# A three-stage mixture-of-experts model on one core: the second group's token ranking is moved into the expert blocks, ranked in bf16, and small waits and loads are moved

## The chip, the cores and the metric

The kernel runs on one core of a Trainium2 chip. The time is device microseconds for one launch, from start to end; smaller is better. The rows below come from one profiled execution of the kernel before.

TensorE (PE) does the matrix products and the transposes, VectorE (DVE) the elementwise work and the reductions, ScalarE (ACT) the table functions and copies, GpSimd (POOL) powers, a few elementwise passes and the indirect transfers, and SyncE (SP) issues the direct transfers. Each engine runs its own instructions strictly in the order of the program; semaphores tie the engines together.

## The reference, cut to what matters

2048 tokens (32 sequences of 64) of width 128 pass through four rounds of attention and feed-forward. The first feed-forward is a plain one. The three others are mixtures of eight experts, two of eight per token in the first two and the nearest of eight in the last:

```
x = x + tanh(g_xattn[i]) * attention_i(norm(x), ctx)
x = x + tanh(g_ffn[i])   * ffn_i(norm(x))          # i = 0 plain; i = 1, 2, 3 experts

# i = 1
tw, ti = top_k(softmax(t @ w_gate), 2); tw = tw / sum(tw)
out = sum over e of  weight_e(t) * (gelu(t @ w1[e] + b1[e]) @ w2[e] + b2[e])
# i = 2:  (silu(t @ wg[e]) * (t @ wu[e])) @ wd[e], two of eight
# i = 3:  (a * silu(g)) @ down_w[e], with the one nearest centroid
```

## The kernel before, in words

The tokens stay on the chip, transposed (width on the partitions). They are cut into four pairs of 512 tokens. Pairs 0 and 2 belong to stream 0, pairs 1 and 3 to stream 1; each stream has its own scratch tiles and PSUM banks. The program has three layers, l = 0, 1, 2. A layer is the attention (layer 0 holds both the plain round and the next attention), the routing, and then the expert stage.

**The woven part.** For every engine a generator per stream (lane_pe, lane_act, lane_dve, lane_pool) writes the instructions of that stream and gives up its turn at each `yield`. `weave` takes a step of stream 0, then one of stream 1, and so on. What stands between two yields is called a slot, and the order of each engine follows from the slots alone. Up to pair 1 the two streams stand at the same slot. After pair 1, stream 1 ranks the tokens of pairs 0 and 1 (group 0), which takes PREP = 2 slots, while stream 0 goes on with pair 2. So in the second half of a layer stream 1 trails by two slots. After pair 3 it ranks group 1 (pairs 2 and 3) in the same way.

**Routing.** route_dve (L1158 to L1189) copies the logits out of PSUM (L1164), takes the top two experts, writes the one-hot choices `pick` and the weights `wts`, waits for the skip path, and gives `route_done` from a one-column copy (L1188). PE waits for `route_done` of a stream ahead of that stream's next pair (rest_pe) and ahead of the expert stage.

**Ranking.** Each token needs its place within its expert's rows. prep_dve sums the choices into msum (L1209, or a copy L1211) and mred (L1212). prep_pe turns them into running counts: one product of msum with a triangle (L1197), seven with ones (L1199), and one of mred with ones (L1200), all in f32. prep_dve then rounds the experts' counts up to blocks (L1215 to L1221), forms the ranks rk (L1222, gives ranks_taken), the rows posi (L1227 to L1230) and the expert of each block, ebi (L1231 to L1234, gives prepared). POOL's dispatch (L1238) scatters the group's token rows to a DRAM buffer, 16 indirect transfers (8 in layer 2).

**Expert stage.** Each layer has 46, 46 and 30 blocks of 128 rows, group 0's first. moe_pe is a pipeline over blocks: take (transpose, L1554, copied by ACT in L1611), up (L1566, L1568), turn (transposes, L1590), down (L1580). moe_act does the activations (L1622, L1635), moe_dve the products (L1658 to L1665) and the weighted output (L1680), SP loads the blocks and stores the results. moe_pe first waits for both streams' route_done and for ranks_taken of both groups:

```
            pe.wait_ge(ranks_taken, NG * l + NG)
            pe.wait_ge(dma_w["moe"], 32 * (l + 1))
```

After the last block POOL gathers the results, and the next layer's pairs add them (L1314 on PE, L1321 on DVE).

**Norms.** For a norm PE forms mean (L315) and mean square (L326), DVE adds an epsilon (L395), POOL raises to the power -1/2 (L373), and PE spreads the result (L335). Where the attention has an output bias, norm_pool adds it to x in the same slot as the power (L377). PE also has filler products that write nothing of use (L298).

Of the kernel before, what the change touches and what calls it, by code (L numbers as in the profile page):

```python
# [13 lines left out]
P = 128  # L14
# [6 lines left out]
NE = 8  # L21
# [71 lines left out]
def build(nc, fin, iin, consts, vecs, weights, out):  # L93
# [13 lines left out]
    with ExitStack() as ctx:  # L107
# [44 lines left out]
        negones = sb("negones", [P, NE])  # L152
        neghalf = sb("neghalf", [P, 4])
        ones = sb("ones", [P, P])
        before = sb("before", [P, P])
# [27 lines left out]
        msum = sb("msum", [P, NE, GS])  # L183
# [181 lines left out]
        def norm_pool(s, c, kind, second=False, biased=None):  # L365
# [792 lines left out]
        def route_dve(s, c, l, p, kind, src, g, b=None):  # L1158
# [5 lines left out]
            link(c, dve.tensor_copy(s.lg[:, :, :].rearrange("p s e -> p (s e)"), s.OY[:, 0:PC * NE]))  # L1164
# [23 lines left out]
            dve.tensor_copy(s.small[:, 16:17], s.small[:, 0:1]).then_inc(*c.give("route_done"))  # L1188
# [3 lines left out]
        def prep_pe(s, c, l, g):  # L1192
            pe = nc.tensor
            pe.wait_ge(counted, NG * l + g + 1)
            pe.wait_ge(s.sems["route_done"], NG * l + g + 1)
            r3 = s.SB[:, 0:NE * GS].rearrange("p (e s) -> p e s", e=NE)
# [3 lines left out]
            pe.matmul(s.SA[:, 0:NE], ones[:, :], mred[:, :], start=True, stop=True).then_inc(ranked, 1)  # L1200
            yield
            yield

        def prep_dve(s, c, l, g):
# [3 lines left out]
            if p == 2:  # L1208
                link(c, dve.tensor_tensor(msum[:, :, :], of[:, 0], of[:, 1], ALU.add))  # L1209
            else:  # L1210
                link(c, dve.tensor_copy(msum[:, :, :], of[:, 0]))  # L1211
# [3 lines left out]
            link(c, dve.tensor_scalar(nbi[:, :], s.SA[:, 0:NE], float(P - 1), None, ALU.add))  # L1215
# [7 lines left out]
                                     scalar=float(P), in1=s.SB[:, 0:NE * GS].rearrange("p (e s) -> p e s", e=NE),  # L1223
                                     op0=ALU.mult, op1=ALU.add).then_inc(ranks_taken, 1)
            dve.wait_ge(ranks_taken, NG * l + g + 1)
# [108 lines left out]
        SINGLE, FF0, WIDE, PREP = 6, 1, 29, 2  # L1334
# [132 lines left out]
        def lane_pe(s, c, l):  # L1467
            for p in pairs_of(s):
                rest_pe(s, c, l, p)
                yield from (a1_pe, a2_pe, a3_pe)[l](s, c, p)  # L1470
                if p % 2 == 1:
                    yield from prep_pe(s, c, l, p // 2)

        def lane_act(s, c, l):
            for p in pairs_of(s):
                yield from (a1_act, a2_act, a3_act)[l](s, c, p)
                if p % 2 == 1:
                    yield from idle(PREP)

        def lane_dve(s, c, l):  # L1480
            for p in pairs_of(s):
                yield from (a1_dve, a2_dve, a3_dve)[l](s, c, p)
                if p % 2 == 1:
# [512 lines left out]
```

## Time and profile before

| | |
|---|---|
| median of three runs | 1429.22 us (1429.12 to 1431.84) |
| the profiled execution | 1419.15 us |
| its span, first to last instruction | 1417.2 us |
| mean granted clock of TensorE | 0.848 of full speed |
| PE busy | 1179.7 us (83%) |
| DVE, ACT, POOL busy | 609.2, 494.6, 368.6 us |

The profiled execution is 10 us under the median, and 1.95 us of it lie around the span. Layer 0's woven part runs from about 22 us to 374 us, its expert stage from 381 us; layer 1's expert stage starts at 984 us, layer 2's at 1328 us. PE is the busiest engine, but its time holds filler products and stretches at the lower clock.

In a row, the first number is the start in us from the start of the span and the second the time from the first start to the last end of the instructions taken together. "x14" is their count: an f32 product shows as two passes. The bracket is the idle time of that engine just before, and what ended it.

### The profile page before, as it was taken

The page shows a single profiled execution, that of the slowest core. Times are in us where ns is not written, and L with a number is a line of the kernel's source. Part 1 is how long each engine was busy: PE and PEld are TensorE (multiplying, and loading weights), DVE is VectorE, ACT ScalarE, POOL GpSimd, SP SyncE. Part 2 cuts the span into 40 slices and gives each one's busy share as a digit, 9 for nine tenths or more (in the row PEclk, how much of TensorE's full clock was granted, in tenths as well). Part 3 has the DMA queues.
Part 4 walks back from the last instruction along what each step waited for, and adds up shares of the span by engine and source line. Part 5 has one row for each costly group of instructions (what it writes and reads, how often), then busy time and mean ns, then how long its engine had stood idle before and what let it go on. Part 6 is the DMA issues. An engine that isn't in the chain of part 4 may idle for free. (4 is left out here: it accounts for less than half of the span.)

```text
span 1417.2 us, 23991 instructions
## 1 busy us (share of the span) xinstructions
PE 1179.7 (83%) x9200; PEld 851.6 (60%) x9200; DVE 609.2 (43%) x1423; ACT 494.6 (35%) x1175; POOL 368.6 (26%) x328
## 2 busy tenths in 40 slices
PE   5988978879679699789897879897796979899785
PEld 4656765656557476775565566465574745766553
DVE  3544454455424235652554674453231343445322
ACT  2533424434235244341242342142342433234241
POOL 2022042230320604521212141503205071241322
PEclk9987779987689899789696999987897985779697
DMA  9000000000322210000000000300212220010122
GB/s 340 3 1 1 2 2 15 7 25 2 110 69 56 60 35 16 16 1 1 1 2 6 5 9 6 142 16 8 62 55 60 75 76 5 0 31 1 36 73 63
DMA packets 54029, 52.87 MB, mean 37 GB/s; under 512 B 6816, under 2 KB 49312, under 8 KB 53024
## 3 DMA queue, kind: packets, MB, share of 16 engines
q1 hardware_dynamic: 48800, 40.85, 9.0%
q0 software_dynamic: 5120, 10.50, 2.4%
q8 instruction: 77, 1.26, 0.4%
q14 instruction: 32, 0.26, 0.1%
HBM read 34.02 MB, written 17.30 MB: 36 GB/s over the span
## 5 line engine op out<-in xcount | busy, mean ns | idle before, releaser
L373 POOL TENSOR_TENSOR small<-small,neghalf 128x4 f32<-128x4 f32 x56 | 56.8, 1023 | 518.1 <-DVE small L395 340.0
L1580 PEld LDWEIGHTS bank<-wmoe,otx 128*128 128x128 f32 x764 | 107.0, 198 | 84.0 <-issue 73.5
L660 DVE TENSOR_REDUCE mx<-bank 128x8 f32<-128x512 f32 x128 | 88.1, 688 | 156.7 <-PE bank L492 138.2
L1273 POOL DMA_INDIRECT yg<-ybuf,posi x80 | 76.4, 955 | 282.3 <-DMA ybuf<-otx 253.2
L1580 PE MATMUL bank<-wmoe,otx 128*128 x764 | 110.9, 284 | 29.6 <-issue 12.5
L577 ACT ACTIVATE probsT<-bank 128x512 f32<-128x512 f32 x128 | 73.7, 597 | 164.5 <-PE bank L504 147.4
L515 PEld LDWEIGHTS bank<-vblk,probsT 128*64 128x64 f32 x2048 | 81.3, 157 | 45.1 <-ACT probsT L577 25.5
L515 PE MATMUL bank<-vblk,probsT 128*64 128x18 f32 x2048 | 92.9, 228 | 14.8 <-ACT probsT L577 12.8
L504 PE MATMUL bank<-csb,probs 128*128 128x128 f32 x512 | 95.6, 328 | 11.2 <-ACT probs L581 9.5
L1247 POOL DMA_INDIRECT xbuf<-rows,posi x80 | 79.2, 990 | 89.3 <-DVE ebi L1234 35.0
L298 PE MATMUL bank<-warm_x,warm_w 128*128 128x224 bf16 x540 | 100.2, 290 | 0.3 <-issue 0.3
L1568 PE MATMUL bank<-wmoe,xTs 128*128 x152 | 90.7, 682 | 5.4 <-issue 2.7
L504 PEld LDWEIGHTS bank<-csb,probs 128*128 128x128 f32 x512 | 69.8, 167 | 34.0 <-issue 20.9
L492 PE MATMUL bank<-qx,qk 32*64 32x256 f32 x1024 | 83.7, 451 | 2.9 <-DVE probs L663 1.7
L663 DVE TENSOR_TENSOR probs<-bank,mx 128x512 f32<-128x512 f32 x128 | 82.8, 686 | 2.2
L581 ACT ACTIVATE probs<-probs 128x512 f32<-128x512 f32 x128 | 74.6, 623 | 16.0 <-DVE probs L663 15.9
L1635 ACT ACTIVATE otx<-bank,vsb 128x128 f32<-128x128 f32 x184 | 52.6, 368 | 76.9 <-PE bank L1590 48.0
L1566 PE MATMUL bank<-wmoe,xTs 128*128 x184 | 73.2, 523 | 1.9 <-issue 1.5
L354 ACT ACTIVATE probs<-bank 128x256 f32<-128x256 f32 x80 | 30.4, 387 | 123.8 <-PE bank L315 122.4
L1662 DVE TENSOR_TENSOR otx<-otx,bank 128x384 f32<-128x384 f32 x46 | 25.5, 554 | 94.8 <-ACT otx L1622 83.3
L1131 POOL TENSOR_TENSOR probs<-probs,mx 128x512 f32<-128x512 f32 x32 | 34.9, 1102 | 112.3 <-DVE mx L1045 112.2
L1590 PE MATMUL bank<-csb,otx 128*128 128x128 f32 x382 | 63.8, 280 | 0.0
(279 smaller groups left out, 2137.4 us busy)
## 6 DMA issues: line engine op xcount, KB each, us to landing
ybuf<-otx SPq DMA_DIRECT2D x122, 64.0 KB
xblk<-xbuf SPq DMA_DIRECT2D x26, 256.0 KB
wmoe<-in_w_moe SPq DMA_DIRECT2D x3, 2048.0 KB, 9.4
wmoe<-in_w_moe SPq DMA_DIRECT2D x1, 3072.0 KB, 11.2
xbuf<-otx SPq DMA_DIRECT2D x2, 1472.0 KB, 19.4
wmoe<-in_w_moe SPq DMA_DIRECT2D x1, 1536.0 KB, 14.5
xbuf<-rows,posi POOLq DMA_INDIRECT x80
yg<-ybuf,posi POOLq DMA_INDIRECT x80
```

The costliest lines, as they stand in the source:

```text
L298: nc.tensor.matmul(s.OY[:, 16 * VCOLS:], warm_w[:, :], warm_x[:, :], start=True, stop=True, skip_group_check=True)
L492: mm = pe.matmul((SA, SB)[g][b2 * SEQ:(b2 + 1) * SEQ, i * T:(i + 1) * T], qT[r, b * SEQ:(b + 1) * SEQ], s.k4[r, :, b, :], start=mask is No ...
L504: mm = pe.transpose(TP[:, b * P:(b + 1) * P], s.probs[:, k % 2, b * P:(b + 1) * P], C("ident"))
L515: mm = pe.matmul(OY[b2 * SEQ:(b2 + 1) * SEQ, at:at + VCOLS], s.probsT[:, k % 2, q:q + SEQ], s.vblk[:, BT * tile + 2 * i + b2, 2 * g + hp, ...
L577: a.activation(s.probsT[:, (k - 1) % 2, :], s.TP[:, :], ACT.Copy).then_inc(*c.give("probsT_taken"))
L581: a.activation(s.probs[:, k % 2, :], s.probs[:, k % 2, :], ACT.Exp).then_inc(*c.give("exped"))
L660: link(c, dve.tensor_reduce(s.mx[:, k % 2, :], s3, AX.X, ALU.max))
L663: dve.tensor_tensor(p3, s3, s.mx[:, k % 2, :].unsqueeze(2).to_broadcast([P, 8, SEQ]), ALU.subtract)\
L1247: nc.gpsimd.indirect_dma_start(xbuf[g].ap(), bass.IndirectOffsetOnAxis(ap=posi[g][:, k * GS + i:k * GS + i + 1], axis=0), rows[g][:, i, :] ...
L1273: nc.gpsimd.indirect_dma_start(yg[:, p % 2, k, i, :], None, ybuf[g].ap(), bass.IndirectOffsetOnAxis(ap=posi[g][:, j:j + 1], axis=0)).then_ ...
L1568: mm = pe.matmul(UP[2 * (na % 2)][:, :], x, wmoe[:, bass.ds(e * (4 * P), 4 * P)], start=True, stop=True)
L1580: mm = pe.matmul(YB[:, 0:P], aT[:, na % 3, ch * P:(ch + 1) * P], wmoe[:, bass.ds(e * (H * P) + at, P)], start=(ch == 0), stop=(ch == H - 1))
```

## The change

1. Group 1 is ranked inside the expert stage. PE writes prep_pe behind the first up product, DVE does the msum sum first, the ranks behind the product of block 0, and rows and experts of blocks behind the product of block 1. PE waits for ranks_taken only ahead of the turn of block 1, whose bank the ranking uses. Group 0 is ranked where it was, between pairs 1 and 3.
2. ones, before and msum are bf16. The product with mred becomes a 64-column product of msum with ones, and DVE reduces it afterwards.
3. route_done is given by the logits' copy, not by a copy of its own behind the skip path.
4. The bias of a norm is added one slot later.
5. PREP is 3: the ranking of group 0 has three slots (msum; ranks; rows), and stream 1 trails by three.
6. A one-column activation on a tile `tables` touches the GELU or SiLU table at the start of the expert stage, and the Exp table at its end.
7. In layer 0 DVE waits for the bias b2 in front of the first output instead of at the start of the stage.

```diff
@@ norm_pool
+            yield
             if biased is not None:
                 x, bias = biased
                 g.tensor_scalar(x, x, bias, None, ALU.add).then_inc(*c.give("x_biased"))
-            yield
@@ route_dve
-            link(c, dve.tensor_copy(s.lg[:, :, :].rearrange("p s e -> p (s e)"), s.OY[:, 0:PC * NE]))
+            dve.tensor_copy(s.lg[:, :, :].rearrange("p s e -> p (s e)"), s.OY[:, 0:PC * NE])\
+               .then_inc(*c.give("route_done"))
+            dve.wait_ge(*c.next("route_done"))
...
             dve.wait_ge(*c.next("skip_added"))
-            dve.tensor_copy(s.small[:, 16:17], s.small[:, 0:1]).then_inc(*c.give("route_done"))
             yield
@@ prep_pe
-            pe.matmul(s.SA[:, 0:NE], ones[:, :], mred[:, :], start=True, stop=True).then_inc(ranked, 1)
+            pe.matmul(bank[:, NE * GS:2 * NE * GS], ones[:, :], msum[:, :, :].rearrange("p e s -> p (e s)"), start=True,
+                      stop=True, skip_group_check=True).then_inc(ranked, 1)
@@ prep_dve
-            dve.tensor_reduce(mred[:, :], msum[:, :, :], AX.X, ALU.add).then_inc(counted, 1)
+            last.then_inc(counted, 1)
             yield
             dve.wait_ge(ranked, NG * l + g + 1)
+            link(c, dve.tensor_reduce(mred[:, :], bank[:, NE * GS:2 * NE * GS].rearrange("p (e s) -> p e s", e=NE), AX.X, ALU.add))
...
+            yield
             dve.wait_ge(ranks_taken, NG * l + g + 1)
@@
-        SINGLE, FF0, WIDE, PREP = 6, 1, 29, 2
+        SINGLE, FF0, PREP = 6, 1, 3
@@ moe_pe
-            pe.wait_ge(ranks_taken, NG * l + NG)
...
+                if n == 1:
+                    pe.wait_ge(ranks_taken, NG * l + NG)
...
+                if it == -1:
+                    prep_pe(l, NG - 1, AT[1])
@@ moe_act
+                if it == -2:
+                    a.activation(tables[:, :], tables[:, :], ACT.Gelu_apprx_tanh if l == 0 else ACT.Silu)
...
+            a.activation(tables[:, :], tables[:, :], ACT.Exp)
@@ moe_dve
-            if l == 0:
-                dve.wait_ge(dma_w["b2"], 16 * NE)
+            prep = prep_dve(c, l, NG - 1, AT[1])
+            next(prep)
...
+                next(prep, None)
+                if l == 0 and it == 2:
+                    dve.wait_ge(dma_w["b2"], 16 * NE)
```

The start of layer 0's expert stage on PE, before: the router products of pair 3 (L1080, L1088), the ranking, the first transposes of blocks.

```order
L1088 MATMUL bank<-vsb,xn 128x8 x4
L1197 MATMUL bank<-msum,before 128x64
L1199 MATMUL bank<-msum,ones 128x8x7
L1199 MATMUL bank<-msum,ones 128x8x6
L1199 MATMUL bank<-msum,ones 128x8x5
L1199 MATMUL bank<-msum,ones 128x8x4
L1199 MATMUL bank<-msum,ones 128x8x3
L1199 MATMUL bank<-msum,ones 128x8x2
L1199 MATMUL bank<-msum,ones 128x8
L1200 MATMUL bank<-mred,ones 128x8
L1554 MATMUL bank<-csb,xblk 128x128 x2
```

The same place now (L1089 is the router product, L1557 the transpose, L1571 the first up product).

```order
L1089 MATMUL bank<-vsb,xn 128x8 x4
L1557 MATMUL bank<-csb,xblk 128x128 x2
L1561 TENSOR_LOAD ebi
L1561 ISA x2
L1571 ISA
L1571 MATMUL bank<-wmoe,xTs 128x512
L1198 MATMUL bank<-msum,before 128x64
L1200 MATMUL bank<-msum,ones 128x8x7
L1200 MATMUL bank<-msum,ones 128x8x6
L1200 MATMUL bank<-msum,ones 128x8x5
```

The ranking's nine products stand behind the first up product now; their last (L1201, 128x64) is followed by the transpose of block 2.

On PE after pair 1 of layer 0, before: what follows the ranking of group 0. L326, L335, L448 and L449 belong to pair 2 in stream 0 until the second L315, which opens pair 3 in stream 1.

```order
L1200 MATMUL bank<-mred,ones 128x8
L326 MATMUL bank<-csb,probs 128x1 x4
L298 MATMUL bank<-warm_x,warm_w 128x224 x4
L335 MATMUL bank<-csb,small 128x128 x4
L315 MATMUL bank<-xs,csb 128x256 x2
L298 MATMUL bank<-warm_x,warm_w 128x224 x4
L448 MATMUL bank<-ctxs,w_early 128x256
L449 MATMUL bank<-un,w_early 128x512
```

And now.

```order
L1201 MATMUL bank<-msum,ones 128x64
L327 MATMUL bank<-csb,probs 128x1 x4
L299 MATMUL bank<-warm_x,warm_w 128x224 x4
L336 MATMUL bank<-csb,small 128x128 x4
L449 MATMUL bank<-ctxs,w_early 128x256
L450 MATMUL bank<-un,w_early 128x512
L451 MATMUL bank<-ctxs,w_early 128x256
L316 MATMUL bank<-xs,csb 128x256 x2
```

Stream 1's first norm (L316) stands one slot further back, behind stream 0's projections.

POOL at the start of layer 0, before: power and bias of stream 0, then of stream 1.

```order
L373 TENSOR_TENSOR small<-small,neghalf 128x4
L377 TENSOR_SCALAR xs<-xs,bog 128x512
L373 TENSOR_TENSOR small<-small,neghalf 128x4
L377 TENSOR_SCALAR xs<-xs,bog 128x512
L604 TENSOR_TENSOR qx<-qk,csb 128x4x256 x2
```

And now.

```order
L374 TENSOR_TENSOR small<-small,neghalf 128x4 x2
L379 TENSOR_SCALAR xs<-xs,bog 128x512 x2
L605 TENSOR_TENSOR qx<-qk,csb 128x4x256 x2
L374 TENSOR_TENSOR small<-small,neghalf 128x4 x4
L379 TENSOR_SCALAR xs<-xs,bog 128x512 x2
```

Both powers stand ahead of both biases.

## Rows read from the trace of the kernel before

**Rows 1.** Page, part 1 (engines) and part 4 (chain, by engine)

```profile
PE 1179.7 (83%) x9200; PEld 851.6 (60%) x9200; DVE 609.2 (43%) x1423; ACT 494.6 (35%) x1175; POOL 368.6 (26%) x328
PE 25%; issue 2%; DVE 2%; another core or an unknown queue 2%; ACT 1%; POOL 1%; DMA 0%; POOLq 0%; DVEq 0%
```

**Rows 2.** Timeline, end of layer 0's woven part: logits of both streams, ranking, first transpose

```profile
364.05 0.19 DVE L1164 COPY lg<-bank 128x32 f32<-128x32 f32 x1 [1.54 <-PE bank L1088]
...
371.87 0.19 DVE L1164 COPY lg<-bank 128x32 f32<-128x32 f32 x1 [2.65 <-PE bank L1088]
...
374.93 0.69 PE L1197 MATMUL bank<-msum,before 128*128 128x64 f32 x2 [3.10 <-DVE mred L1212]
...
375.41 3.10 PE L1199 MATMUL bank<-msum,ones 128*128 128x56 f32 x14
...
378.97 0.17 DVE L1215 TENSOR_SCALAR nbi<-bank 128x8 int32<-128x8 f32 x1 [4.10 <-PE bank L1200]
...
380.30 0.22 DVE L1222 SCALAR_TENSOR_TENSOR rk<-base,bank 128x64 f32<-128x64 f32 x1
...
380.99 0.45 PE L1554 MATMUL bank<-csb,xblk 128*128 128x128 f32 x1 [2.06 <-DVE rk L1222]
...
382.21 0.18 DVE L1234 TENSOR_SCALAR ebi<-ebf 128x23 int32<-128x23 f32 x1
```

**Rows 3.** Timeline, the same places of layer 1 (first two) and layer 2

```profile
974.85 0.19 DVE L1164 COPY lg<-bank 128x32 f32<-128x32 f32 x1 [2.66 <-PE bank L1088]
...
983.28 0.22 DVE L1222 SCALAR_TENSOR_TENSOR rk<-base,bank 128x64 f32<-128x64 f32 x1
...
1319.40 0.19 DVE L1164 COPY lg<-bank 128x32 f32<-128x32 f32 x1 [5.32 <-PE bank L1092]
...
1327.11 0.22 DVE L1222 SCALAR_TENSOR_TENSOR rk<-base,bank 128x64 f32<-128x64 f32 x1
```

**Rows 4.** Lines L1199 and L298: weight loads in f32 and bf16, ns min/median/max

```profile
L1199 PEld LDWEIGHTS bank<-msum,ones x84: 333/333/333, 192.8 to 1324.9; 128*128 128x128 f32 x84
L298 PEld LDWEIGHTS bank<-warm_x,warm_w x540: 95/98/291, 17.8 to 1305.5; 128*128 128x128 bf16 x180
```

**Rows 5.** Windows of PE: window, its length, busy (count), granted clock, DMA share, GB/s

```profile
372.00:381.00 9.00, 4.02 (x19) 0.50 0.46 66
```

**Rows 6.** Timeline, the filling of layer 0's expert pipeline

```profile
382.76 2.07 PE L1568 MATMUL bank<-wmoe,xTs 128*128 x2 [0.48 <-ACT xTs L1611]
...
386.95 1.28 ACT L1635 ACT_TABLE_LOAD   x1 [1.59 <-PE bank L1590]
...
389.70 0.30 PE L1554 MATMUL bank<-csb,xblk 128*128 128x128 f32 x1 [1.46 <-issue]
```

**Rows 7.** Timeline of PE and DVE after pair 1: layer 0 (first two), layer 1

```profile
189.94 2.04 PE L315 MATMUL bank<-xs,csb 128*128 128x256 f32 x4 [5.11 <-issue]
...
196.25 0.99 PE L326 MATMUL bank<-csb,probs 128*128 128x1 f32 x4
...
754.03 1.20 PE L315 MATMUL bank<-xs,csb 128*128 128x256 f32 x2
...
748.97 0.75 DVE L1321 SCALAR_TENSOR_TENSOR xs<-bank,tg,xs 128x512 f32<-128x512 f32 x1 [1.17 <-PE bank L1314]
```

**Rows 8.** Timeline of POOL and PE, first norm of layer 0

```profile
23.46 1.57 POOL L377 TENSOR_SCALAR xs<-xs,bog 128x512 f32<-128x512 f32 x1
25.02 1.03 POOL L373 TENSOR_TENSOR small<-small,neghalf 128x4 f32<-128x4 f32 x1
26.10 0.65 PE L335 MATMUL bank<-csb,small 128*128 128x128 f32 x4 [1.95 <-POOL small L373]
```

**Rows 9.** Chain of waits, first softmax of layer 2's attention: start, us, what

```profile
1152.16 1.28 ACT L581
```

**Rows 10.** Windows by stage, both halves of layer 2's woven part (columns: all five engines, clock)

```profile
1130.00:1230.00 100.00, 83.07 (x744) 59.68 (x743) 38.60 (x93) 32.18 (x63) 40.38 (x34) 0.74 0.11 41
1230.00:1328.00 98.00, 83.74 (x783) 63.69 (x781) 44.67 (x121) 31.07 (x62) 26.78 (x22) 0.78 0.04 12
```

More of the change, by code:

```diff
@@ L152, in build @@
         negones = sb("negones", [P, NE])
+        tables = sb("tables", [P, 1])
         neghalf = sb("neghalf", [P, 4])
-        ones = sb("ones", [P, P])
-        before = sb("before", [P, P])
+        ones = sb("ones", [P, P], BF16)
+        before = sb("before", [P, P], BF16)
         upto = sb("upto", [P, NE, NE])
@@ L182, in build @@
         ebi = [sb(f"ebi{g}", [P, NBMAX], I32) for g in range(NG)]
-        msum = sb("msum", [P, NE, GS])
+        msum = sb("msum", [P, NE, GS], BF16)
         mred = sb("mred", [P, NE])
@@ L1187, in route_dve, with prep_pe @@
             dve.wait_ge(*c.next("skip_added"))
-            dve.tensor_copy(s.small[:, 16:17], s.small[:, 0:1]).then_inc(*c.give("route_done"))
             yield
-        def prep_pe(s, c, l, g):
+        def prep_pe(l, g, bank):
             pe = nc.tensor
             pe.wait_ge(counted, NG * l + g + 1)
-            pe.wait_ge(s.sems["route_done"], NG * l + g + 1)
-            r3 = s.SB[:, 0:NE * GS].rearrange("p (e s) -> p e s", e=NE)
+            r3 = bank[:, 0:NE * GS].rearrange("p (e s) -> p e s", e=NE)
             pe.matmul(r3, before[:, :], msum[:, :, :], start=True, stop=False)
@@ L1208, in prep_dve @@
             if p == 2:
-                link(c, dve.tensor_tensor(msum[:, :, :], of[:, 0], of[:, 1], ALU.add))
+                last = dve.tensor_tensor(msum[:, :, :], of[:, 0], of[:, 1], ALU.add)
             else:
-                link(c, dve.tensor_copy(msum[:, :, :], of[:, 0]))
-            dve.tensor_reduce(mred[:, :], msum[:, :, :], AX.X, ALU.add).then_inc(counted, 1)
+                last = dve.tensor_copy(msum[:, :, :], of[:, 0])
+            last.then_inc(counted, 1)
             yield
             dve.wait_ge(ranked, NG * l + g + 1)
-            link(c, dve.tensor_scalar(nbi[:, :], s.SA[:, 0:NE], float(P - 1), None, ALU.add))
+            link(c, dve.tensor_reduce(mred[:, :], bank[:, NE * GS:2 * NE * GS].rearrange("p (e s) -> p e s", e=NE), AX.X, ALU.add))
+            link(c, dve.tensor_scalar(nbi[:, :], mred[:, :], float(P - 1), None, ALU.add))
             link(c, dve.tensor_scalar(nbi[:, :], nbi[:, :], 7, None, ALU.logical_shift_right))
@@ L1222, in prep_dve @@
             dve.scalar_tensor_tensor(out=rk[:, :, :], in0=base[:, :].unsqueeze(2).to_broadcast([P, NE, GS]),
-                                     scalar=float(P), in1=s.SB[:, 0:NE * GS].rearrange("p (e s) -> p e s", e=NE),
+                                     scalar=float(P), in1=bank[:, 0:NE * GS].rearrange("p (e s) -> p e s", e=NE),
                                      op0=ALU.mult, op1=ALU.add).then_inc(ranks_taken, 1)
+            yield
             dve.wait_ge(ranks_taken, NG * l + g + 1)
@@ L1470, in lane_pe @@
                 yield from (a1_pe, a2_pe, a3_pe)[l](s, c, p)
-                if p % 2 == 1:
-                    yield from prep_pe(s, c, l, p // 2)
+                if p == 1:
+                    nc.tensor.wait_ge(s.sems["route_done"], NG * l + 1)
+                    prep_pe(l, 0, s.SB)
+                    yield from idle(PREP)
         def lane_act(s, c, l):
@@ L1476, in lane_act @@
                 yield from (a1_act, a2_act, a3_act)[l](s, c, p)
-                if p % 2 == 1:
+                if p == 1:
                     yield from idle(PREP)
@@ L1482, in lane_dve @@
                 yield from (a1_dve, a2_dve, a3_dve)[l](s, c, p)
-                if p % 2 == 1:
-                    yield from prep_dve(s, c, l, p // 2)
+                if p == 1:
+                    yield from prep_dve(c, l, 0, s.SB)
         def lane_pool(s, c, l, extra):
@@ L1490, in lane_pool @@
                 yield from (a1_pool, a2_pool, a3_pool)[l](s, c, p)
-                if p % 2 == 1:
+                if p == 1:
                     yield from idle(PREP)
@@ L1647, in moe_act, with moe_dve @@
                     act(it)
-        def moe_dve(l):
+            a.activation(tables[:, :], tables[:, :], ACT.Exp)
+        def moe_dve(l, c):
             dve = nc.vector
@@ L1841, in _ @@
                 dve.memset(negones[:, :], -1.0)
+                dve.memset(tables[:, :], 0.0)
                 dve.memset(warm_w[:, :], 1.0)
@@ L1879, in _ @@
                     weave(*(lane_dve(s, c, l) for s, c in zip(streams, cs)))
-                    moe_dve(l)
+                    moe_dve(l, cs[1])
                 for p in range(NPAIR):
```

4 lines of the change are left out of this document (1 added, 3 removed).

## The prediction, made before the changed kernel ran

> **What bounds the kernel now.** I read the page first. PE is busy 83% of the span, and the chain that ended last gives a quarter of the span to PE and 2% to each of DVE, plain issue and waits that the trace cannot name [rows 1]. So most of the time is PE's own order of work, and a change that takes no PE work away gains only where PE stands still for others. I therefore looked in the timeline for PE's idle time at the four places that the diff touches: the start of the expert stage, the turn from pair 1 to the second half of a layer, the first norms, and the table loads. I read each gap by the instruction that ends it.
>
> **The start of the expert stage.** In layer 0 the last logits are copied by 372.06 (371.87 + 0.19). PE then waits 3.10 us for msum and mred, ranks from 374.93 until DVE can go on at 378.97, waits 2.06 us for the ranks (done at 380.52), and takes block 0 at 380.99 [rows 2]. Now take(0) needs only the logits' copy: the rows of group 0 have long been in the buffer, and the token rows of pair 3 are copied by ACT before the logits. So the start moves from 380.52 to 372.06, 8.46 us. Layer 1 gives the same (983.50 - 975.04 = 8.46), layer 2 7.74 (1327.33 - 1319.59) [rows 3]. Together 24.7 us.
>
> What comes back: PE still ranks, but behind the first up product, and this delays all that follows. In f32 the ranking took 4.04 us (374.93 to 378.97). It has 18 passes there, and 14 of them took 3.10 us, 0.22 each [rows 2]. In bf16 there are nine passes. The trace has no bf16 product of 64 columns. Its weight load alone is 95 to 291 ns, median 98, against 333 ns in f32 [rows 4]; nine of these are 0.9 to 2.6 us. I take 1.3 us, nearer to the median row, since f32 passes too lie closer together (0.22) than their loads last. Three layers: -3.9 us.
>
> DVE now does the reduction and the ranks (1.55 us from 378.97 to 380.52, plus a reduction of some 0.25) between the products of blocks 0 and 1, and the rows (1.9 us, from 380.52 to 382.39) between those of blocks 1 and 2. I followed the order of the fill: after up(0) ends, PE has ranking 1.3, a transpose and up(1) to about +3.0, turn(0) to +3.6, up(2) to +5.0. DVE ends the ranks at about +3.2 and product(1) at +3.9, before turn(1) wants it at +5.0; product(2) ends near +6.6, before turn(2) at about +8. So this hides, under PE's own fill, with a spare of about 1 us per layer. If the cover is gone it costs at most its own length, 1.8 + 1.9 = 3.7 us a layer. I take 0.3 a layer, -0.9. The scatter of group 1 starts as late in absolute time as before, and its rows are wanted 23 blocks later, so that wait stays covered. POOL's queue and SP's have nothing new ahead of them; SP's b2 load starts some 2.3 us earlier, with the logits, and its new wait on DVE stands behind three products and ahead of the first output, as late as the load ever needed.
>
> Sum at this place: 24.7 - 3.9 - 0.9 = 19.9 us; bounds 24.7 - 2.7 = 22 and 24.7 - 7.8 - 11 = 6.
>
> **The tables.** In layer 0 ACT loads the GELU table for 1.28 us inside the fill, after it had waited 1.59 us for the first turn, and PE then stands 1.46 us before its next transpose [rows 6]. Touched right after take(0), the load lies under up(0). I take 1.3 us, bounds 0 and 1.5. In layers 1 and 2 the load lies under the first up product already: 0. The load of Exp stands on the chain of layer 2 for 1.28 us [rows 9]; behind the last activation it lies under the last outputs and gathers. In layer 1's attention it is mostly covered. I take 1.3 + 0.3 = 1.6, bounds 0.5 and 2.6. The rows show an activation starting 0.02 us behind each load's end, so nothing but the load is paid. The Trainium skill, page "ScalarE: Activation LUTs", section "What ACT_TABLE_LOAD costs", adds a drain of about 1.38 us to each load of 1.28; the trace agrees on the load and shows no drain behind it. By the page the two loads on the path would be worth 5.3 us, not 2.6.
>
> **The turn after pair 1.** Two things hold PE here. In layer 0 it stands 5.11 us before pair 2's first product at 189.94, until route_done behind the whole routing; then the f32 ranking runs up to 196.25, ahead of L326 [rows 7]. Layers 1 and 2 have the same two, there with L1314 and L1321 in between; L315 follows the ranking at 754.03 in layer 1. The bf16 ranking gives back 4.04 - 1.3 = 2.7 us, three times 8.1; this stands in PE's order before work that was ready. The earlier route_done moves L1314, but the next work needs L1321, which stands on DVE behind the whole routing. So the 5.1 us are not all to be had: DVE idled 1.17 us before L1321, for L1314 [rows 7], and with the two copies of L1188 gone that is 1.3 us; I take the same in layer 2. In layer 0 msum on DVE, also behind the routing, decides when PE can rank; I put that at 2.0 of the 5.11. That is 4.6, of which I take half, 2.3, because stream 1 follows three slots later and does not profit alone. Sum 10.4; bounds 4 (half of the ranking, nothing else) and 12.7.
>
> **The biases.** Stream 1's power waits behind stream 0's bias, 1.57 us, and PE stands 1.95 us until 26.10 [rows 8]. This stands at three places, all in first halves (two norms in layer 0, one in layer 2). Now both powers come first: up to 1.5 us each, 4.5 in all. Only stream 1 gains, while PE could work for stream 0; I take half, 2.3, bounds 0 and 4.5. In the second halves, where the streams don't meet in the norm, nothing.
>
> **The lag.** With PREP = 3 stream 1 trails by three slots. What a lag costs is seen at the end of layer 0: stream 0's logits come at 364.05, stream 1's at 371.87, so two slots with little to fill them take 7.8 us [rows 2], 3.9 a slot. One more slot lengthens the tail by up to 3.9 us, and stream 0 comes through one slot earlier in exchange, since its own slots are no longer shared; what remains I put at 1.7 us a layer, -5 in all. From both sides: -12 (three times 3.9) and +3, as a lag can also let DVE and PE of the two streams meet better.
>
> **The sum.** 19.9 + 1.3 + 1.6 + 10.4 + 2.3 - 5 = 30.5 us. Against the profiled execution this is 1419.15 - 30.5 = 1388.6; against the median, 10 us higher, 1398.7. I say 1399. A gain of so many waits is fixed in microseconds, so I subtract it from either.
>
> **Rivals.**
> (a) The start is given back in the fill. DVE's ranking pushes product(1) and product(2), and PE waits at turn(1). For: 3.7 us of DVE work a layer in a place with 1 us to spare, at a clock where PE's own steps vary. Against: the order above. Price up to 3 x 3.7 = 11, and if the unnamed waits (2% of the span, 28 us) also grow, since the expert stage now runs longer under POOL's scatters, a few more. Result 1409 to 1420.
> (b) Everything adds: bias 4.5, turn 12.7, lag 0, and the clock. From 372 to 381 PE is granted 0.50, its lower level of 1.2 GHz, with 4.02 us of work in 9.00 [rows 5], and the first up products take 1.04 us each [2.07 for two, rows 6]. Without the gaps PE is fed sooner, and the first blocks may run at 2.4 GHz sooner, up to 1 us a layer. Sum 30.5 + 2.2 + 2.3 + 5 + 3 = 43; 1386. The Trainium skill, "TensorE: Matmul & The Clock Gate", section "What's actually happening", says that activity releases the throttle; that speaks for this rival.
> (c) Slower: the lag of three slots lets the same stages of both streams meet on one engine in the second halves. Its place is there, about 170, 215 and 90 us long. What such a meeting can do: layer 2's two halves do the same work for two pairs each, with lags of 0 and 2, and differ in PE's clock (0.74 and 0.78) and by some 10 us once the ranking and the routing's tail are taken off [rows 10]. If the third slot undoes that in each layer by 12 us, 36 us are lost against a gain of 35.5 without the lag; it decides from there. Result 1430 to 1440.
> (d) The change does not do what it says: take(0) waits for something else. Then the 19.9 is lost and 1419 remains. Token rows and weights are there by the trace, so little speaks for it.
>
> **How the numbers follow.** The forecast, 1391 to 1409: 0.60. Rival (b), 1380 to 1391: 0.15. Rival (a), 1409 to 1420: 0.12. Rival (d) with parts lost elsewhere, 1417 to 1430: 0.05, of which 0.02 within 0.2%. Rival (c): 0.08, of which 0.02 within 0.2%. A measurement of this kernel can tell about 0.2%, 2.9 us, from no change. So faster 0.90, same 0.04, slower 0.06. The range leaves out the far ends of (b), and (c) and (d): 1384 to 1416.
>
> **What would show it.** Right: in the new trace the first take of each expert stage starts within 0.5 us of the last logits' copy; the ranking on PE lasts near 1.3 us and stands behind the first up; no wait of PE at turn(1); the GELU load lies beside an up product; L326 follows pair 1 some 4 us sooner in layer 0; PE's wait before the second L335 is near 0.4 us. Wrong: turn(1) waiting for DVE (rival a); second halves of a layer longer than before by more than 3 us between the ranking and the last logits (rival c); up products behind the start still at 1 us each for ten us (against b). The prediction fails most likely in the lag, the one term whose size no row gives directly.

## The result and the profile after

The changed kernel takes 0.9651 of the time of the kernel before, with an interval of 0.9622 to 0.9679. Of the 1429.22 us shown, that is 49.9 us, or 1379.3 us. The forecast was 1399, its range began at 1384: the direction and the order of size are right, the gain is 1.6 times the forecast one. The profiled execution took 1374.56 us with a span of 1372.7, 44.5 us less than before.

Runs of one kernel differ by 10 to 37 us here (1372.5 to 1398.5 for the changed one), and they differ with TensorE's mean granted clock. This turns out to be a part that the forecast lacked, so the clock stands beside most times below. The ratios leave out runs more than 1.5% above the fastest of their kernel (two of twelve of the changed one), the table by clock further down has all.

Page of the changed kernel, part 1 (PE's line) and part 4 (chain, by engine), to be held against [rows 1]:

```profile
PE 1152.0 (84%) x9146; PEld 824.4 (60%) x9146; DVE 607.3 (44%) x1412; ACT 497.4 (36%) x1182; POOL 366.9 (27%) x328
PE 5%; issue 1%; POOL 0%; DMA 0%; DVE 0%; ACT 0%; another core or an unknown queue 0%; POOLq 0%
```

The work is nearly the same: 54 PE instructions fewer of 9200, all in the six rankings (nine products for eighteen passes each). The chain is followed back over 6% of the span here and a third of it before, so its shares can't be held against each other.

To find where the time went, I cut both spans at the last logits' copy of pair 1 and of pair 3 in each layer. The windows are, in order, the first and second half of layer 0, its expert stage with the first half of layer 1, and so on. Columns: window, length, PE busy (count), granted clock, DMA share, GB/s. Before:

```profile
20.00:186.36 166.36, 147.33 (x1531) 0.86 0.10 35
186.36:371.87 185.51, 156.49 (x1558) 0.85 0.03 10
371.87:743.90 372.03, 316.50 (x2150) 0.87 0.12 35
743.90:974.85 230.95, 193.71 (x1460) 0.86 0.08 28
974.85:1226.91 252.06, 210.26 (x1410) 0.82 0.15 48
1226.91:1319.40 92.49, 80.33 (x766) 0.80 0.04 12
1319.40:1417.00 97.60, 68.10 (x304) 0.81 0.22 63
```

After:

```profile
20.00:179.03 159.03, 144.45 (x1538) 0.89 0.11 37
179.03:358.94 179.91, 151.50 (x1545) 0.86 0.03 10
358.94:726.69 367.75, 315.75 (x2145) 0.87 0.12 35
726.69:947.53 220.84, 186.87 (x1447) 0.88 0.08 29
947.53:1190.49 242.96, 203.82 (x1403) 0.84 0.16 50
1190.49:1280.53 90.04, 77.29 (x757) 0.82 0.04 13
1280.53:1372.70 92.17, 65.89 (x295) 0.83 0.22 66
```

The differences are -7.3, -5.6, -4.3, -10.1, -9.1, -2.5 and -5.4 us. The gain lies in every stretch, and in six of seven the granted clock is higher. The three windows that begin with an expert stage gave 18.8 of the 44.3 us. These are windows of one execution of each kernel, and the first one moves by 7.7 us between two kernels in which it is written alike (the last row shown in this document), so no single difference is the gain of one part.

**Start of the expert stage.** Timeline of layer 0, the place of [rows 2] and [rows 6]:

```profile
358.94 0.19 DVE L1165 COPY lg<-bank 128x32 f32<-128x32 f32 x1 [2.72 <-PE bank L1089]
...
359.45 0.45 PE L1557 MATMUL bank<-csb,xblk 128*128 128x128 f32 x1 [0.55 <-issue]
...
360.22 1.28 ACT L1652 ACT_TABLE_LOAD   x1
...
361.25 2.07 PE L1571 MATMUL bank<-wmoe,xTs 128*128 x2 [0.52 <-issue]
...
363.12 0.26 PE L1198 MATMUL bank<-msum,before 128*128 128x64 bf16 x1
363.19 0.42 PE L1200 MATMUL bank<-msum,ones 128*128 128x56 bf16 x7
...
363.46 0.21 PE L1201 MATMUL bank<-msum,ones 128*128 128x64 bf16 x1
...
365.55 0.22 DVE L1223 SCALAR_TENSOR_TENSOR rk<-base,bank 128x64 f32<-128x64 f32 x1
...
366.79 0.60 PE L1595 MATMUL bank<-csb,otx 128*128 128x128 f32 x4
...
369.57 1.05 PE L1583 MATMUL bank<-wmoe,otx 128*128 x8
```

The first take starts 0.32 us behind the logits' copy. The nine products take 0.55 us in all (363.12 to 363.67), where eighteen passes took 4.04 and the forecast had 1.3. The table load starts 1.03 us ahead of the first up product and ends 0.25 us into it. The ranks (L1223) are done at 365.77, and the turn of block 1 (L1595) follows at 366.79 without a wait. The first output (L1583) starts 10.4 us behind the logits, where it was 19.5 (391.53 - 372.06), a gain of 9.0; the forecast's terms give 8.2 here.

**Turn and biases.** Timeline after pair 1 in layer 0 and layer 1, and the first norm, as in [rows 7] and [rows 8]:

```profile
182.60 0.22 DVE L1209 TENSOR_TENSOR msum<-pick 128x64 bf16<-128x64 f32 x1
182.96 0.21 PE L1198 MATMUL bank<-msum,before 128*128 128x64 bf16 x1 [3.20 <-DVE msum L1209]
...
183.28 1.84 PE L327 MATMUL bank<-csb,probs 128*128 128x1 f32 x8
...
731.44 0.21 PE L1198 MATMUL bank<-msum,before 128*128 128x64 bf16 x1 [5.46 <-DVE msum L1209]
...
731.76 2.05 PE L316 MATMUL bank<-xs,csb 128*128 128x256 f32 x4
...
22.61 2.12 POOL L374 TENSOR_TENSOR small<-small,neghalf 128x4 f32<-128x4 f32 x2 [22.18 <-DVE small L396]
...
24.79 0.65 PE L336 MATMUL bank<-csb,small 128*128 128x128 f32 x4 [0.43 <-POOL small L374]
```

L327 follows pair 1's logits (179.03) by 4.3 us for 9.9; L316 in layer 1 (726.69) by 5.1 for 10.1. PE now waits for msum on DVE, as the working said. Both powers run together, and PE waits 0.43 us for the second, where it was 1.95.

So the waits went where they were expected to go. That alone does not give 50 us.

### The profile page after: what moved, and what is told of

The parts are those of the page before. It is cut to its first block and busy times, and to the rows that moved or that the text cites. A ratio compares the mean times of both kernels' runs of the same rounds, so it can differ in the third digit from the quotient of the medians.

```text
span 1372.7 us, 23880 instructions
## 1 busy us (share of the span) xinstructions
PE 1152.0 (84%) x9146; PEld 824.4 (60%) x9146; DVE 607.3 (44%) x1412; ACT 497.4 (36%) x1182; POOL 366.9 (27%) x328
## 5 line engine op out<-in xcount | busy, mean ns | idle before, releaser
L1583 PEld LDWEIGHTS bank<-wmoe,otx 128*128 128x128 f32 x764 | 108.7, 202 | 98.2 <-issue 88.2
L1583 PE MATMUL bank<-wmoe,otx 128*128 x764 | 113.1, 288 | 41.8 <-issue 15.2
L516 PEld LDWEIGHTS bank<-vblk,probsT 128*64 128x64 f32 x2048 | 77.3, 150 | 40.1 <-ACT probsT L578 22.9
L516 PE MATMUL bank<-vblk,probsT 128*64 128x18 f32 x2048 | 89.1, 223 | 12.8 <-ACT probsT L578 11.8
L1571 PE MATMUL bank<-wmoe,xTs 128*128 x152 | 91.4, 686 | 6.6 <-issue 4.9
L505 PE MATMUL bank<-csb,probs 128*128 128x128 f32 x512 | 89.3, 314 | 8.8 <-ACT probs L582 8.2
L505 PEld LDWEIGHTS bank<-csb,probs 128*128 128x128 f32 x512 | 65.8, 159 | 31.9 <-issue 20.8
L493 PE MATMUL bank<-qx,qk 32*64 32x256 f32 x1024 | 81.0, 437 | 2.8 <-DVE probs L664 2.3
L336 PE MATMUL bank<-csb,small 128*128 128x128 f32 x224 | 44.0, 342 | 26.4 <-POOL small L374 26.4
L1595 PE MATMUL bank<-csb,otx 128*128 128x128 f32 x382 | 64.7, 282 | 0.0
## 6 DMA issues: line engine op xcount, KB each, us to landing
xbuf<-otx SPq DMA_DIRECT2D x2, 1472.0 KB, 19.9
```

The lines of the kernel that those rows point to most:

```text
L493: mm = pe.matmul((SA, SB)[g][b2 * SEQ:(b2 + 1) * SEQ, i * T:(i + 1) * T], qT[r, b * SEQ:(b + 1) * SEQ], s.k4[r, :, b, :], start=mask is No ...
L505: mm = pe.transpose(TP[:, b * P:(b + 1) * P], s.probs[:, k % 2, b * P:(b + 1) * P], C("ident"))
L516: mm = pe.matmul(OY[b2 * SEQ:(b2 + 1) * SEQ, at:at + VCOLS], s.probsT[:, k % 2, q:q + SEQ], s.vblk[:, BT * tile + 2 * i + b2, 2 * g + hp, ...
L1571: mm = pe.matmul(UP[2 * (na % 2)][:, :], x, wmoe[:, bass.ds(e * (4 * P), 4 * P)], start=True, stop=True)
L1583: mm = pe.matmul(YB[:, 0:P], aT[:, na % 3, ch * P:(ch + 1) * P], wmoe[:, bass.ds(e * (H * P) + at, P)], start=(ch == 0), stop=(ch == H - 1))
```

## The experiments

Theory A, from the forecast: each part is worth its waits, a fixed number of microseconds. Theory B: beside the waits, the change moves the mean granted clock, and that is worth more than 3 us. Ratios are to the kernel before, timed side by side on the same chip. Unless said otherwise a diff is against the changed kernel; what it takes out has a minus.

**Group 1 ranked ahead of the expert stage again (e1).**

```diff
@@ moe_pe
+            prep_pe(l, NG - 1, AT[1])
+            pe.wait_ge(ranks_taken, NG * l + NG)
             pe.wait_ge(dma_w["moe"], 32 * (l + 1))
...
-                if n == 1:
-                    pe.wait_ge(ranks_taken, NG * l + NG)
...
-                if it == -1:
-                    prep_pe(l, NG - 1, AT[1])
@@ moe_dve
-            next(prep)
+            for _ in prep:
+                pass
...
-                next(prep, None)
```

> The changed kernel with one part undone: group 1 is ranked ahead of the expert stage again (in bf16). By the terms: each layer's first take waits again for choices, ranking and ranks, some 2.3 + 0.3 + 1.3 + 1.8 us after the logits, and the ranking leaves the fill (-1.3), so about 4.5 us a layer, 13 us in all; ratio to the kernel before 0.974 where the changed kernel has 0.965. By the rival that the fill gives the early start back (DVE's ranking delays the products), 0 to 5 us, ratio 0.966 to 0.968.

Measured 0.966 (0.9605 to 0.9715): no difference that can be told from the changed kernel's 0.9651. In its trace (PE, layer 0; the last logits' copy ends at 358.71) the wait is there:

```profile
363.77 0.47 PE L1559 MATMUL bank<-csb,xblk 128*128 128x128 f32 x1 [1.91 <-DVE rk L1223]
...
373.86 1.05 PE L1585 MATMUL bank<-wmoe,otx 128*128 x8
```

The first output comes 15.2 us behind the logits for 10.4. The span is 9.1 us longer, 3.3, 3.4 and 2.7 of it between an expert stage's start and the next cut. So the move is worth 5 us a layer at the first output and 3 by the next cut in this trace. In the timed runs it is 1.3 us for the whole kernel by the ratio, uncertain by 9, which rules out theory A's 13, and 5.8 us at an equal clock (table below). The part that gives the change its name is a small one once the ranking is short.

**The ranking in f32 again (e2).**

```diff
-        ones = sb("ones", [P, P], BF16)
-        before = sb("before", [P, P], BF16)
+        ones = sb("ones", [P, P])
+        before = sb("before", [P, P])
@@
-        msum = sb("msum", [P, NE, GS], BF16)
+        msum = sb("msum", [P, NE, GS])
```

> The changed kernel with ones, before and msum in f32 again (18 passes for 9). By the terms: 2.7 us for each of six rankings, 16 us; ratio 0.976. By the rival that the ranking of group 0 was never on the path, since stream 0's squares and DVE set the end there: 8 us or less, ratio below 0.971. By the rival that the higher clock is the larger part of the gain: any value in 0.965 to 0.985, with a granted clock lower by 0.005 for each 6.5 us.

Measured 0.9795 (0.9741 to 0.9849): 0.0144, or 20.6 us, worse than the changed kernel. This is the largest single part, and the rival that the ranking of group 0 was off the path falls. At an equal clock (table below) 14.3 us of it remain; some 6 go with the clock, 0.848 for 0.855, so the rival of the clock holds for the smaller part.

**route_done behind the skip path again (e3)** (the two edits of route_dve undone).

> The changed kernel with route_done given behind the skip path again. By the terms 2.3 us at the turns after pair 1 (0 to 4.6), and at the start of the expert stages the first take goes from the logits' copy back to the end of the routing, 2.4 us a layer, 7 us: together about 9 us, ratio 0.971. By the rival that the idle PE also loses its clock there: 15 us or more, ratio 0.976, with a lower granted clock.

Measured 0.9692 (0.964 to 0.9744), 5.9 us worse (9.8 at an equal clock), with overlapping intervals, so it is likely and not shown; theory A had 9. The granted clock did not fall (0.856), so the rival did not show.

**Two slots again (e4).**

```diff
-        SINGLE, FF0, PREP = 6, 1, 3
+        SINGLE, FF0, PREP = 6, 1, 2
@@ lane_dve
-                    yield from prep_dve(c, l, 0, s.SB)
+                    prep = prep_dve(c, l, 0, s.SB)
+                    next(prep)
+                    yield
+                    next(prep)
+                    next(prep)
+                    yield
```

> The changed kernel with PREP = 2: stream 1 trails by two slots again, the ranks and the rows of group 0 in one slot. By the forecast's term the third slot costs 5 us, so this is faster: ratio 0.962 (0.957 to 0.965). By the rival that the third slot itself gains, since the second halves became 5.6, 10.1 and 2.5 us shorter in the traces where the forecast gave 1.8 a layer: slower by 5 to 12 us, ratio 0.969 to 0.974.

Measured 0.9649 (0.9584 to 0.9714): the same time as with three slots, uncertain by 10 us. So neither the forecast's 5 us nor most of the rival's 5 to 12 is ruled out; at an equal clock two slots are 1.9 us faster. The runs spread from 1380.9 to 1411.0 us, and the mean clock is 0.844 for 0.855. In the profiled one the second half of layer 0 is the slow place (PE's window):

```profile
181.38:377.84 196.46, 168.26 (x1545) 0.77 0.03 9
```

16.6 us more than the changed kernel's second half, at 0.77 for 0.86. This is where I began to tell time at a given clock from the clock.

**The biases first (e5), and no touches of the tables (e6)** (each undone alone).

```diff
@@ e5: norm_pool
-            yield
             if biased is not None:
                 x, bias = biased
                 g.tensor_scalar(x, x, bias, None, ALU.add).then_inc(*c.give("x_biased"))
+            yield
@@ e6: moe_act
-                if it == -2:
-                    a.activation(tables[:, :], tables[:, :], ACT.Gelu_apprx_tanh if l == 0 else ACT.Silu)
-            a.activation(tables[:, :], tables[:, :], ACT.Exp)
```

> The changed kernel with the bias added in the slot of the power again. By the forecast's term 2.3 us (0 to 4.5), ratio to the kernel before 0.967. In the traces the first half of layer 0 became 7.3 us shorter, where only two biases lie: by the rival that the two waits also set which stretches run at the lower clock, 5 us and more, ratio 0.969 to 0.975, with a lower granted clock.

> The changed kernel without the touches of the tables. By the terms 1.3 + 1.6 = 2.9 us (0.5 to 4.1), ratio 0.967. By the rival with a drain behind each load 5.4 us, ratio 0.969. By the rival that nothing of it is on the path: 0.965.

Biases: 0.9726 (0.9674 to 0.9778), 10.7 us worse (7.1 at an equal clock); with both kernels' intervals that is 2 to 19, so the forecast's 2.3 stands at the edge. The granted clock is the same (0.856). Whether three waits of 1.5 us cost more than 4.5 is not settled. Tables: 0.9653 (0.9611 to 0.9695), no difference, uncertain by 7 us (1.3 us the other way at an equal clock). The 1.28 us loads lay on a chain, but no run shows that taking them off it moved an end.

**The third slot alone (e7), and a fourth (e8).** e7 is the kernel before with the ranking in three slots; e8 is the changed kernel with an empty fourth.

```diff
@@ e7, against the kernel before: prep_pe and prep_dve get one more yield
-        SINGLE, FF0, WIDE, PREP = 6, 1, 29, 2
+        SINGLE, FF0, WIDE, PREP = 6, 1, 29, 3
@@ e8
-        SINGLE, FF0, PREP = 6, 1, 3
+        SINGLE, FF0, PREP = 6, 1, 4
                     yield from prep_dve(c, l, 0, s.SB)
+                    yield
```

> The kernel before with the third slot alone: its ranking in three slots, stream 1 three slots behind, all else as it was. By the forecast's term 5 us slower (-3 to 12), ratio 1.0035. By the theory from the first runs, that the lag does little at a given clock (some 2 us slower) but lifts the granted clock by about 0.012 (0.844 with two slots, 0.855 with three), each 0.01 being worth 11 us: 8 to 13 us faster, ratio 0.991 to 0.995.

> The changed kernel with a fourth, empty slot: stream 1 trails by four. By the price of a slot at the tail, 3.9 us a layer less what overlaps, 2 to 12 us slower than with three, ratio 0.967 to 0.973. By the theory that more lag means more of the higher clock: up to 8 us faster, ratio 0.960.

e7: 0.9896 (0.9857 to 0.9935), faster by 15 us with nothing removed, at a mean clock of 0.851 for 0.839. Theory A had it 5 us slower. At an equal clock it is 1.8 us slower, so what it gains goes with the clock. e8: 1.0116 (1.0074 to 1.0158), 66 us slower than with three slots, at 0.802. One empty slot costs that much neither at the tail (14.5, 9.9 and 13.0 us between the streams' logits, for 9.3, 8.5 and 11.1) nor in work. The windows of PE in e8, the second halves of layers 0 and 2, and then the two places in layer 0 where the clock falls:

```profile
179.56:412.12 232.56, 196.14 (x1541) 0.65 0.03 8
1244.62:1361.54 116.92, 103.54 (x757) 0.59 0.03 10
...
212.00:216.00 4.00, 2.46 (x27) 1.00 0.17 53
216.00:220.00 4.00, 0.00 (x0) 0.50 0.14 49
220.00:272.00 52.00, 49.79 (x402) 0.50 0.00 1
272.00:276.00 4.00, 3.16 (x8) 0.50 0.00 0
276.00:280.00 4.00, 3.51 (x38) 0.82 0.00 0
...
338.90:412.10 73.20, 65.78 (x467) 0.50 0.02 4
```

And the timeline of e8 at the first of them:

```profile
216.10 0.96 POOL L1249 DMA_INDIRECT xbuf<-rows,posi  x1 [0.30 <-issue]
216.69 0.69 DVE L661 TENSOR_REDUCE mx<-bank 128x8 f32<-128x512 f32 x1 [5.16 <-remote]
...
219.55 0.60 ACT L578 ACTIVATE probsT<-bank 128x512 f32<-128x512 f32 x1 [5.96 <-remote]
...
220.20 1.05 PE L516 MATMUL bank<-vblk,probsT 128*64 128x18 f32 x16 [5.75 <-ACT probsT L578]
```

While POOL scatters group 0, DVE and ACT stand still for 5.16 and 5.96 us. The PE products that they wait for by the code end at 213.58 (L493) and 214.17 (L505), so some 3 and 5 us of this are for nothing that the trace can name. PE idles 5.75 us, its clock goes from 2.4 to 1.2 GHz, and it stays there for the next 52 us, although PE is busy for 49.79 of them with the softmax's products. What that costs can be estimated from windows of the changed kernel with the same kind of products, at the upper and at the lower level:

```profile
232.20:251.29 19.09, 16.86 (x251) 1.00 0.01 2
211.70:232.20 20.50, 19.68 (x157) 0.50 0.05 16
```

That is 13.1 products a us for 7.7. The 402 of e8 would take some 31 us at the upper level, 21 less, so the gap and what followed it are some 27 of the 53 us by which this half is longer than the changed kernel's (232.6 for 179.9). The other 26 were not taken apart; the second stretch at 0.50, 73 us long, begins behind a wait of PE of only 2.15 us (at 336.86), again beside POOL's scatter, whose last transfer is issued at 334.45, and with DVE standing 3.26 us for nothing named. So it does not take a gap of 6 us.

**The fillers between the softmax steps (e9, e10).** If that is so, the products that write nothing of use matter more than their work. e9 doubles them, e10 takes them away.

```diff
-WARM_CENTRE, WARM_MEAN, WARM_PROJ, WARM_HEADS = 4, 4, 3, (1, 2)
+WARM_CENTRE, WARM_MEAN, WARM_PROJ, WARM_HEADS = 4, 4, 3, (2, 4)
@@ e10
+WARM_CENTRE, WARM_MEAN, WARM_PROJ, WARM_HEADS = 4, 4, 3, (0, 0)
```

> The changed kernel with twice the filler products between the softmax steps, (2, 4) for (1, 2): 216 more products of 224 columns, 0.13 us each at the higher clock, 0.19 at the lower, up to 28 to 41 us more work for PE. By the theory that order alone sets the time: 5 to 30 us slower, ratio 0.969 to 0.985, the work that falls into idle stretches free. By the theory that the granted clock in the softmax stretches is what moves the time: a clock above 0.87 and no slower, or faster, ratio 0.955 to 0.965.

> The changed kernel without the filler products between the softmax steps, (0, 0): 216 products less. By the theory that order alone sets the time: 0 to 15 us faster, ratio 0.955 to 0.965. By the theory of the clock: the softmax stretches fall to the lower clock and stay there, mean clock under 0.80, 30 to 80 us slower, ratio 0.985 to 1.02.

e10: 1.0099 (1.0064 to 1.0134), 64 us slower than the changed kernel with 288 products less (252 for 540 in the traces; the 216 of the expectation was miscounted), at a clock of 0.780. Its second halves of layers 0 and 2:

```profile
196.51:392.57 196.06, 170.96 (x1474) 0.70 0.03 9
1238.01:1344.79 106.78, 96.48 (x721) 0.60 0.04 11
```

e9: 0.9679 (0.9631 to 0.9728), at 0.874: the same time as the changed kernel within the intervals, and the closest runs of all (1377.3 to 1387.4). Theory A, that order alone sets the time, falls with e10. With e9 the other side shows: more clock at the price of more work, and no gain.

**Fillers at the end of the woven part (e11), and a mixture (e12).** e11 puts fillers into the last pair's routing norm in layers 0 and 1; e12 adds (1, 3) fillers in the softmax and drops the tables.

```diff
-                keep_warm(s, WARM_MEAN)
+                keep_warm(s, WARM_MEAN + tail[0])
...
                 mm.then_inc(*c.give("spread"))
+                keep_warm(s, tail[1])
@@ route_pe
-            yield from norm_pe(s, c, kind, src, after)
+            yield from norm_pe(s, c, kind, src, after, tail=(12, 6) if l < 2 and p == NPAIR - 1 else (0, 0))
```

> The changed kernel with filler products in the idle stretches of the last pair's routing norm in layers 0 and 1 (12 behind the mean squares, 6 behind the spread). By the theory of the clock: the router products and the first two up products run at 2.4 GHz, 1.3 + 1.9 us a layer saved, up to 6 us, ratio 0.961. By the theory of order alone: 0 to 3 us slower, ratio 0.965 to 0.967.

> The changed kernel with the same tail fillers, (1, 3) fillers between the softmax steps, and no touches of the tables. By the theory of the clock: clock near 0.87 and up to 10 us faster than the changed kernel, ratio 0.957 to 0.963. By the theory that filler work costs what it saves: 0.964 to 0.968.

e11: 0.9614 (0.9566 to 0.9662), the fastest measured, though its interval overlaps the changed kernel's, so a gain is likely and not shown. The streams' logits lie 8.2 and 6.9 us apart for 9.3 and 8.5, but the first up product of layer 0 is as slow as before:

```profile
364.53 0.96 PE L1090 MATMUL bank<-vsb,xn 128*128 128x8 f32 x8
...
367.74 2.07 PE L1572 MATMUL bank<-wmoe,xTs 128*128 x2 [0.48 <-issue]
```

The router products now take 0.96 us for 1.72, at the upper clock, which falls again ahead of the first up product. e12: 0.9669 (0.9616 to 0.9723), no gain.

**The kernel before with bf16 (e13), and with bf16 and the third slot (e14).** The three tiles and mred in bf16, the rest as before; e14 has e7's edit too.

> The kernel before with its six rankings in bf16 alone (nine passes for eighteen, in the old places). By the forecast's terms 2.7 us each, 16 us, ratio 0.989. By the changed kernel's trace, where the nine products take 0.55 us for 4.04: 3.5 us each, 21 us, ratio 0.985. With a higher granted clock on top, as the step back to f32 suggests (0.0144 in the ratio, 0.007 of clock): to 0.980.

> The kernel before with bf16 rankings and the third slot, group 1 still ranked ahead of the expert stage, biases and route_done as before. If both parts act apart: the third slot's 0.990 times the bf16 ranking's 0.985, 0.975, and what is missing to 0.965 belongs to route_done, the biases and the place of the ranking (14 us). If the third slot acts only where the ranking is long: 0.982 or more.

e13: 0.9829 (0.9783 to 0.9875), 24.4 us. e14: 0.9817 (0.977 to 0.9864): with bf16 in place the third slot adds nothing, where alone it gave 15 us. The two do not add up. What remains to 0.9651, 24 us, belongs to the rest of the change: the place of group 1's ranking, route_done and the biases, whose undoing cost 1.3, 5.9 and 10.7 us, and whatever they give only together.

**All runs together.** Within each kernel time falls as the mean granted clock rises. One straight line for each kernel, with a common slope, through all 174 executions of the kernels here leaves 2.9 us between line and run; the slope is 11.2 us for each 0.01 of clock.

| kernel | ratio | mean clock | us at a clock of 0.85 |
|---|---|---|---|
| before | 1 | 0.839 | 1418.1 |
| before, third slot (e7) | 0.9896 | 0.851 | 1419.9 |
| before, bf16 (e13) | 0.9829 | 0.848 | 1398.0 |
| before, both (e14) | 0.9817 | 0.852 | 1401.6 |
| changed | 0.9651 | 0.855 | 1389.8 |
| group 1 ahead (e1) | 0.966 | 0.856 | 1395.6 |
| f32 (e2) | 0.9795 | 0.848 | 1404.1 |
| route_done late (e3) | 0.9692 | 0.856 | 1399.6 |
| two slots (e4) | 0.9649 | 0.844 | 1387.9 |
| bias first (e5) | 0.9726 | 0.856 | 1396.9 |
| no tables (e6) | 0.9653 | 0.857 | 1388.5 |
| four slots (e8) | 1.0116 | 0.802 | 1401.2 |
| tail fillers (e11) | 0.9614 | 0.866 | 1391.2 |
| fillers mixed (e12) | 0.9669 | 0.869 | 1402.5 |
| fillers doubled (e9) | 0.9679 | 0.874 | 1409.4 |
| fillers gone (e10) | 1.0099 | 0.780 | 1362.5 |

The last four rows carry other amounts of filler work, which the last column shows. With 2.9 us between line and run and 6 to 12 runs in most rows, differences under some 3 us in the last column are not read, and the rows far from 0.85 (e8, e10) lean on the common slope. At an equal clock the changed kernel is 28.3 us faster than before. The forecast's sum of waits was 30.5. The other 18 us go with the clock, 0.016 at 11.2 us for 0.01.

But 18 us is the most that the clock itself can have given, because the waits that went away had stood at the lower level. PE's windows of the kernel before at the three starts of the expert stage:

```profile
372.06:380.52 8.46, 4.01 (x18) 0.50 0.45 66
975.04:983.50 8.46, 4.01 (x18) 0.50 0.00 0
1319.59:1327.33 7.74, 4.01 (x18) 0.50 0.00 1
```

Taking 24.7 us at 0.50 out of some 1430 at 0.839 raises the mean by 0.006 although no product runs faster, and at 11.2 us for 0.01 that is 7 of the 18 us. By this estimate the waits gave some 35 us and the clock some 11; no run parts the two. The line describes the runs; that the clock is a cause is shown by e10 and by the fall in e8, not by the line.

## Why the prediction was right or wrong

**The start of the expert stage** was right in its mechanism: the first take 0.3 us behind the logits, no wait at the turn of block 1, the table load covered, 9.0 us at the first output where the terms gave 8.2. But the 19.9 us hold several parts, and I had put the place first. By the experiments the shorter ranking is some 10 of it (three times 3.5); the place alone is worth 1 us in the timed runs (e1, uncertain by 9), 6 at an equal clock and 9 in the trace.

**The bf16 ranking** was under-sized. The step "I take 1.3 us" came out at 0.55: products of 8 to 64 columns pass at about 0.06 us each, less than the median of a weight load (98 ns), which I took as nearest. Six times 0.75 is 4.5 us. In the kernel before, e13 gives 20.1 us at an equal clock, where 3.5 us a ranking make 21.

**The tables** (1.6 + 1.3) showed no worth in e6, which can't tell 2.9 us from nothing by its ratio and has 1.3 us the other way at an equal clock. A load on the chain is not yet a load whose removal moves the end.

**The turn** gave 5.6 and 5.1 us in layers 0 and 1 at the two places shown, where the term had 4.7 and 4.0 before I halved the earlier start. e3 puts route_done as a whole at 5.9 us, the turn and the expert stages' starts together.

**The biases** behaved in the rows as forecast (0.43 us of wait for 1.95), and cost 2 to 19 us when undone. The term of 2.3 was likely too small; the reason is open.

**The lag** failed in sign where it could be told. The step "what remains I put at 1.7 us a layer, -5 in all" had only the tail, where the third slot indeed costs 1.5, 0.9 and 1.9 us. In the kernel before it gains 15 us alone (e7), since it changes how much runs at the lower clock; in the changed kernel its worth is nothing within 10 us (e4). Rival (c) had the right place, the second halves, but it came true for four slots and not for three.

**The step that put the forecast out of its range** is "A gain of so many waits is fixed in microseconds, so I subtract it from either", with the clock left to rival (b) at "up to 1 us a layer", 3 us at the first up products. Those run at 2.07 us as before. That the step fails is shown by e7, where a change of order with nothing removed gained 15 us and moved the clock from 0.839 to 0.851. The other terms do not carry the miss: with 4.5 more for bf16, nothing for the lag and nothing for the tables, the sum is 30.5 + 4.5 + 5 - 2.9 = 37.1 us, and 1392 would still lie in the range. Some 13 us to the measured 1379.3 remain, about what the clock is estimated at above; a larger worth of the biases could be part of it.

Rival (b) had the direction, and with 1386 it is nearer to the result than the forecast, but only in part for its reason: its lag of 0 fits e4, its sooner clock at the first blocks did not come. The two windows of layer 2 that I had read for rival (c), 0.74 and 0.78, were the sign: halves of the same work differed in clock, the one with the lag of two had the higher, and I used it only for what a third slot might undo.

The first half of layer 0 shows how large this is. It is written alike in the kernel before and in e7, and took 166.4 us at 0.86 there and 174.1 at 0.82 here:

```profile
20.00:194.10 174.10, 155.06 (x1531) 0.82 0.10 32
```

## What to carry to other kernels

Where the granted clock of a PE-bound stretch is not at its upper level throughout, a sum of waits is only half a forecast: list the stretches at the lower level first, and look at what the engine did ahead of each of them, for here waits of 5.75 and 2.15 us stood ahead of 52 and 73 us at the lower level. Then time each part alone, as the part that names a change can be the smallest; here the type of a 64-column product was worth more than the reordering of the stage around it. And give a forecast for such a kernel a range that holds the spread of its own runs by clock, here 11 us for each 0.01.

## What the runs showed of the hardware that I had not expected

After an idle gap of 5.75 us TensorE went to 1.2 GHz and stayed there for 52 us in which it was busy for 49.79 (e8); the work there is the softmax's products, mostly f32 of 18 to 256 columns, with 30 fillers. In the same half a wait of 2.15 us stood ahead of another 73 us at 1.2 GHz, busy for 65.78. Taking all fillers from that kind of stretch made the kernel 64 us slower (e10). DVE and ACT stood still at the same moment, some 3 and 5 us beyond the products that they wait for, while GpSimd's indirect transfers ran (e8), with no releaser in the trace; what holds them was not tested. Nine bf16 products of 8 to 64 columns take 0.55 us, their eighteen passes in f32 4.04 us.
